# Softmax sums taken from columns of ones between the value columns, and states built by pairs of heads

## The edit

The value tile VP holds a one after each value column, so that one matmul of 32 weight columns gives 16 value sums and 16 exponential sums, interleaved by partition; the two quads of a half use banks 6 and 7. ScalarE copies each bank to QV and issues transfers: the sums go to a compact tile ZC (64 partitions x 64), the values are packed into QV. VectorE inverts ZC (and multiplies by the terrace mix in layer 0), SyncE writes it to DRAM, ScalarE issues two broadcasting reads back over QV, and VectorE multiplies. The states use weighted values instead of weighted keys, by pairs of heads: seven pieces for each half, each of four matmuls into groups of 32 partitions; VectorE masks the small result into a stage, and SyncE sorts it into KVB with eight transfers. The EARLIER offsets are all new, the modelled steps are changed to match, and host-side weight orders follow. In the program's first turn the FP4 input also waits for weight transposes.

```diff
+STATE_PIECES = ((0, 1, 3), (0, 4, 3), (0, 7, 1), (1, 3, 3), (1, 6, 2), (2, 5, 3), (3, 7, 1))
+def values_of(VP, chunks, heads):
+    return VP[:, chunks, heads, :].rearrange("p c j (s x) -> p (c j s) x", x=2 * DH + 1)[:, :, 0:2 * DH:2]
...
-        WK = sb("WK", [P, 2, T])
-        VP = sb("VP", [P, NC, 8, 64])
+        WV = sb("WV", [P, 2, 3 * P])
+        VP = sb("VP", [P, NC, 8, 2 * (2 * DH + 1)])
...
+        QV = sb("QV", [P, 2, T])
+        ZC = sb("ZC", [2 * NC * NSEG, SEG])
+        z_rows = nc.dram_tensor("z_rows", (2, 2, 2, 4, T), F32).ap()
...
 # SyncE
+                            for p in range(8):
+                                pair = slice(32 * (p // 2), 32 * (p // 2) + 32)
+                                sp.dma_start(KVB[p:P:8, :, pair], state_stage(half)[p * DH:(p + 1) * DH]).then_inc(state_in.sem, 16)
...
+                            sp.wait_ge(*inverted[L].at(now, half + 1))
+                            sp.dma_start(z_rows[L, half].rearrange("s j (k n) -> (s j k) n", n=SEG), ZC[:, :]).then_inc(inverse_out[L].sem, 16)
...
 # TensorE: state(half, m)
-                        for c in range(chunks):
-                            mm = pe.matmul(d[:, r, :], WK[:, n % 2, c * P:(c + 1) * P], v_plain(VP, c, half),
-                                           start=(c == 0), stop=(c == chunks - 1))
+                        weighted = WV[:, n % 2, 0:count * P].rearrange("p (r j s e) -> p r j e s", r=count, j=4, s=2)
+                        for j in range(4):
+                            mm = pe.matmul(slot(now, key)[32 * j:32 * j + 32, 32 * (r - 1):32 * (r - 1 + count)],
+                                           KTM[:, c, half * P + 32 * j:half * P + 32 * j + 32], weighted[:, :, j, :, :],
+                                           start=(m == 0), stop=(m == LAST_PIECE), skip_group_check=True)
...
 # TensorE: values0 (values1 likewise)
-                        for bank in (6, 7):
-                            for j in range(4):
-                                wt = VP[:, c, 4 * half + j, 32 * s:32 * s + 32] if bank == 6 else ONE[:, 32 * s:32 * s + 32]
-                                mm = pe.matmul(ps[32 * j:32 * j + 32, bank, c * P:c * P + w], wt, E0[:, i % E0_RING, j, 0:w],
-                                               start=(s == 0 and c == 0), stop=(s == 1 and c == NC - 1), skip_group_check=True)
+                        for j in range(4):
+                            mm = pe.matmul(ps[32 * j:32 * j + 32, 6 + s, c * P:c * P + w], VP[:, c, 4 * half + j, 32 * s:32 * s + 32],
+                                           E0[:, i % E0_RING, j, 0:w], start=(c == 0), stop=(c == NC - 1), skip_group_check=True)
...
 # ScalarE: a new stream
+                    def closing(L):
+                        for q in range(4):
+                            half, s = q // 2, q % 2
+                            yield ("cp", L, q)
+                            act.wait_ge(*pv_done[L].at(now, 4 * (q + 1)))
...
+                            if half == 1:
+                                act.wait_ge(*y_ready[L].at(now, 1))
...
+                            act.activation(QV[:, s, :], ps[:, 6 + s, :], ACT.Copy).then_inc(sums_copied[L].sem, 1)
+                            yield ("zc", L, q)
+                            act.wait_ge(*sums_copied[L].at(now, q + 1))
+                            if half == 1:
+                                act.wait_ge(*inverse_out[L].at(now, 16))
+                            act.dma_start(ZC[32 * s:32 * s + 32, :], QV[1 - s:P:32, s, :]).then_inc(divisors_in[L][s].sem, 16)
+                            if s == 1:
+                                act.wait_ge(*divisors_in[L][0].at(now, 16 * (half + 1)))
+                                act.dma_start(QV[1:P:2, 0, :], QV[1:P:2, 1, :]).then_inc(packed[L].sem, 16)
+                                yield ("rd", L, half)
+                                act.wait_ge(*inverse_out[L].at(now, 16 * (half + 1)))
+                                act.wait_ge(*divisors_in[L][1].at(now, 16 * (half + 1)))
+                                act.wait_ge(*packed[L].at(now, 16 * (half + 1)))
+                                for head in range(2):
+                                    act.dma_start(QV[head:P:2, 1, :], z_rows[L, half, head].unsqueeze(1).to_broadcast([4, DH, T]))                                        .then_inc(inverse_in[L].sem, 16)
...
 # VectorE: closing(L)
-                            yield from linked(dve.reciprocal(rd[:, :], ps[:, 7, :]), ("C", L, half, 1))
+                            for src in range(2):
+                                dve.wait_ge(*divisors_in[L][src].at(now, 16 * (half + 1)))
+                            ins = dve.reciprocal(ZC[:, :], ZC[:, :])
+                            if L == 0:
+                                yield from linked(ins, ("C", L, half, 1))
+                                ins = dve.tensor_tensor(ZC[:, :], ZC[:, :], tw[0:2 * NC * NSEG, :], ALU.mult)
+                            ins.then_inc(inverted[L].sem, 1)
+                            yield ("C", L, half, 2 - L)
+                            dve.wait_ge(*inverse_in[L].at(now, 32 * (half + 1)))
...
-                            dve.tensor_tensor(KVB[:, 1:4, :], d[:, 1:4, :], bd[:, :].unsqueeze(1).to_broadcast([P, 3, P]), ALU.mult)
-                            dve.tensor_tensor(KVB[:, 4:8, :], d[:, 4:8, :], bd[:, :].unsqueeze(1).to_broadcast([P, 4, P]), ALU.mult)\
+                            dve.tensor_tensor(state_stage(half), d, bd[:, 0:32].unsqueeze(1).to_broadcast([P, NSEG - 1, 32]), ALU.mult)\
...
 # GpSimd: keys()
-                                pool.tensor_tensor(dst, keys, wts, ALU.mult).then_inc(wk_ready.sem, 1)
+                                pool.tensor_tensor(dst, values, wts, ALU.mult).then_inc(wk_ready.sem, 1)
```

More of the change, by code:

```diff
@@ L270, in attention @@
             self.add("ACT", parts, ("mxc", L, q), 0.5, [("PE", ("mx", L, q))], frees=("mx", L, q))
-            self.add("SP", parts, ("rows", L, q), 0.3, [("ACT", ("mxc", L, q))], late=2.4)
+            self.add("SP", parts, ("rows", L, q), 0.3, [("ACT", ("mxc", L, q))], late=2.8)
             if L == 0:
@@ L296, in attention @@
-            self.add("DVE", f"close{L}", ("C", L, h, 1), 0.62, [("DVE", ("C", L, h, 0))])
+            self.add("DVE", f"close{L}", ("C", L, h, 0), 0.45, [("ACT", ("zc", L, q))])
             if L == 0:
[L298 to L307, removed]
@@ new lines, in attention @@
+                self.add("DVE", f"close{L}", ("C", L, h, 1), 0.15, [("DVE", ("C", L, h, 0))])
+            self.add("SP", f"close{L}", ("zo", L, h), 0.1, [("DVE", ("C", L, h, 1 - L))], late=2.4)
+            self.add("ACT", f"close{L}", ("rd", L, h), 0.1, [("SP", ("zo", L, h))], late=4.0)
+            self.add("DVE", f"close{L}", ("C", L, h, 2 - L), 0.6, [("ACT", ("rd", L, h))] + ([("PE", ("o", 0, NC - 1))] if L == 1 else []))
+            if L == 0:
+                self.add("DVE", f"close{L}", ("C", L, h, 3), 0.6, [("DVE", ("C", L, h, 2)), ("ACT", ("linc", h))])
+                for m, (c, r, count) in enumerate(STATE_PIECES):
+                    n = len(STATE_PIECES) * h + m
+                    self.add("POOL", "keys", ("wk", n), 0.19 + 0.12 * count, [("ACT", ("wTc", q - 1)), ("ACT", ("wTc", q))]
+                             + ([("PE", ("kv", *divmod(n - 2, len(STATE_PIECES))))] if n >= 2 else []))
+                    self.add("PE", "kv", ("kv", h, m), 0.25, [("POOL", ("wk", n))], 1 if m == 0 else 0)
+                self.add("DVE", "state", ("ks", h), 0.3, [("PE", ("kv", h, LAST_PIECE))], frees=("kv", h))
+                self.add("SP", "state", ("kb", h), 0.6, [("DVE", ("ks", h)), ("PE", ("lin", h - 1))], late=4.0)
+                self.add("PE", "kv", ("lin", h), 1.6, [("SP", ("kb", h))], 1)
+                self.add("ACT", "lin", ("linc", h), 0.75, [("PE", ("lin", h))], frees=("lin", h))
@@ L430, in plan @@
                 owner[KW_BANK], taken[KW_BANK] = None, done[s]
-            if engine == "PE" and s.name[0] not in ("V", "kw") and (s.name[0] != "kv" or s.name[2] == NSEG - 1):
+            if engine == "PE" and s.name[0] not in ("V", "kw") and (s.name[0] != "kv" or s.name[2] == LAST_PIECE):
                 self.fills.append(s.name if s.name[0] != "kv" else s.name[0:2])
@@ L675, in build @@
         max_rows_in = [[Signal(f"max_rows_in_stack{L}_{q}", 3 * 16, (1, 3)[L]) for q in range(4)] for L in (0, 1)]
-        sums_read = pair("value_sums_read", 2)
-        y_ready = Signal("attention_out_ready", 2, 1)
+        sums_copied = pair("value_sums_copied", 4)
+        divisors_in = [[Signal(f"divisors_gathered{L}_{s}", 2 * 16, (1, 3)[L]) for s in range(2)] for L in (0, 1)]
+        packed = pair("values_packed", 2 * 16)
+        inverted = pair("divisors_inverted", 2)
+        inverse_out = pair("inverses_out", 2 * 16)
+        inverse_in = pair("inverses_spread", 2 * 2 * 16)
+        y_ready = pair("attention_out_ready", 2)
+        state_in = Signal("states_by_feature", 2 * 8 * 16, 1)
```

(117 more changed lines are left out.)

87 lines of the change are left out of this document (41 added, 46 removed), and 35 rows, old and new, of the table EARLIER.

## The computation

```python
# layer 0, attention (its input is a layer norm of x)
att_t = softmax(where(causal & own_or_previous_segment, q @ k.T / sqrt(16), -inf))
out_t = att_t @ v
att = softmax(where(causal, q @ k.T / sqrt(16), -inf))
pcs = (att * exp(index_decays)).sum(over the rows of a segment)
w = scan over segments(carry * mega + pcs), exclusive; w = w / (w.sum(-1) + 1e-5)
kv = einsum('bhrs,bshd,bshe->brhde', w, k, v)        # one state per segment and head
out_lin = einsum('brlhd,brhde->bhrle', q_of_segment, kv)
x = x + (tw * out_t + (1 - tw) * out_lin) @ Wc.T     # tw = sigmoid(terrace_mix)
x = x + fp4_mlp(layernorm(x))
# layer 1, attention with LoRA weights and ALiBi
x = x + (softmax(q @ k.T / sqrt(16) + alibi + mask) @ v) @ Wp.T
x = x + 0.5 * (fc2(silu(fc1(layernorm(x)))))
```

## Baseline

| | before |
|---|---|
| time, median of 3 runs | 1859.98 us (1859.21 to 1867.35) |
| profiled execution: time, span | 1860.58 us, 1858.6 us |
| TensorE busy (PE) | 1682.2 us, 91% |
| TensorE weight loads (PEld, beside PE) | 989.5 us, 53% |
| VectorE (DVE) | 1492.0 us, 80% |
| ScalarE (ACT) | 850.1 us, 46% |
| GpSimd (POOL) | 364.3 us, 20% |
| mean granted TensorE clock | 0.956 |
| DMA packets | 76260, 75.67 MB |

### One profiled run, no edit

The page is one execution under the profiler, slowest core; times in us unless marked ns, Lnnn a source line. Parts: engine busy times, 40 slices in busy tenths (PEclk is TensorE's granted clock), DMA queues, the critical chain, the costliest instruction groups (busy, mean ns, idle before and its releaser), DMA issues. The chain is left out here.

```text
span 1858.6 us, 33929 instructions
## 1 busy us (share of the span) xinstructions
PE 1682.2 (91%) x12272; PEld 989.5 (53%) x12272; DVE 1492.0 (80%) x3952; ACT 850.1 (46%) x2043; POOL 364.3 (20%) x646
## 2 busy tenths in 40 slices
PE   4787887998999999998999989998999989997987
PEld 1354445554575556654575545654565545755634
DVE  6899787978888788978889688878889887786743
ACT  2643282437625365436625276344634366243231
POOL 2151013211122022120222021220221101320020
PEclk9799888998999999998999989999999989999998
DMA  9403305140322312150332202341321402300500
GB/s 198 62 24 61 42 5 79 20 51 13 47 48 35 46 35 34 29 68 13 48 47 36 35 25 36 48 54 28 47 36 33 50 13 36 48 2 0 81 2 12
DMA packets 76260, 75.67 MB, mean 41 GB/s; under 512 B 8575, under 2 KB 74543, under 8 KB 76079
## 3 DMA queue, kind: packets, MB, share of 16 engines
q1 hardware_dynamic: 63422, 60.92, 24.3%
q10 hardware_dynamic: 12672, 12.58, 2.2%
HBM read 17.77 MB, written 4.19 MB: 12 GB/s over the span
## 5 line engine op out<-in xcount | busy, mean ns | idle before, releaser
L863 PE MATMUL ps<-ST 111*128 111x256 bf16 (+7 forms) x1024 | 265.2, 319 | 55.5 <-ACT E L1248 35.3
L1248 ACT ACTIVATE E<-ps,NM 128x256 f32<-128x256 f32 (+3 forms) x512 | 258.7, 514 | 85.1 <-DVE NM L1561 57.8
L1554 DVE TENSOR_REDUCE BM<-ps 128x8 f32<-128x512 f32 (+2 forms) x384 | 228.0, 594 | 29.5 <-PE ps L864 27.2
L1605 DVE TENSOR_REDUCE TM<-ps 128x1 f32<-128x384 f32 (+3 forms) x384 | 210.3, 593 | 43.8 <-PE ps L864 43.1
L1280 ACT ACTIVATE E<-ps 128x1024 f32<-128x1024 f32 (+3 forms) x256 | 170.2, 702 | 143.3 <-PE ps L968 83.2
L1824 POOL TENSOR_SCALAR_AFFINE_SELECT E<-E 128x512 f32<-128x512 f32 x128 | 85.3, 666 | 765.4 <-ACT E L1266 765.4
L1834 POOL TENSOR_SCALAR_AFFINE_SELECT E<-E 128x256 f32<-128x256 f32 x256 | 126.1, 498 | 519.3 <-ACT E L1280 517.7
L864 PE MATMUL ps<-M,idb 128*128 128x128 bf16 x1024 | 209.5, 231 | 0.0
L863 PEld LDWEIGHTS ps<-ST 96*128 96x128 bf16 (+1 forms) x1024 | 104.4, 103 | 185.0 <-ACT E L1248 67.5
L1104 PE MATMUL ps<-WgT,hTB 128*128 128x352 f32 x512 | 164.5, 469 | 0.6 <-ACT hTB L1176 0.5
L1646 DVE RECIPROCAL rd<-ps 128x512 f32<-128x512 f32 x32 | 107.3, 3352 | 37.3 <-PE ps L983 20.8
(11 more groups left out here) (181 smaller groups left out, 3047.1 us busy)
## 6 DMA issues: line engine op xcount, KB each, us to landing
ST<-PT SPq DMA_DIRECT2D x384, 128.0 KB, 6.0
xn_keys<-in_x ACTq DMA_DIRECT2D x8, 512.0 KB, 3.9
xA<-in_x ACTq DMA_DIRECT2D x8, 512.0 KB, 3.8
out<-xC ACTq DMA_DIRECT2D x8, 512.0 KB, 2.9
ST<-MXT SPq DMA_DIRECT2D x192, 4.0 KB
w<-in_fc_q SPq DMA_DIRECT2D x2, 1024.0 KB
Wqkv<-in_wqkvT SPq DMA_DIRECT2D x2, 768.0 KB, 5.2
xB<-in_fc_s SPq DMA_DIRECT2D x2, 512.0 KB, 3.6
```

Source lines behind the costliest of these rows:

```text
L863: pe.matmul(d, ST[0:K, 0, p, c * P:(c + 1) * P], ST[0:K, 1, p, 0:w], start=True, stop=False)
L1248: ins = act.activation(E[:, i % 4, jj, 0:w], slot(now, key)[:, n * T // 2:n * T // 2 + w], ACT.Exp, bias=NM[:, i % 4, jj:jj + 1], accum_ou ...
L1554: return bm, counted(dve.tensor_reduce(bm, d.rearrange("p a (g n) -> p a g n", n=SEG), X, ALU.max))
L1605: dve.tensor_reduce(TM[:, c, positions], d, X, ALU.max, negate=True).then_inc(frees(now, key), 1)
```

## A guess before measuring

TensorE was taken to bound the kernel; losing some 207 us of work (26 per element), at share 0.93, saves about 137 us in middle turns plus 15 at the ends: 1860 - 152 = 1708 us, between 1645 and 1785.

## On the chip

Run time went up by 3.4%.

The changed kernel took 1924.98 us (median of 4 runs, 1918.23 to 1932.73) against 1861.97 us before (4 runs, 1859.21 to 1867.35): a ratio of 1.0336, 95% interval 1.0289 to 1.0384.

A forecast was written before the change was run, and what follows sets the result against it.

The forecast's parts named there:

- Mostly behind other elements' work: In each half's closing, transfer waits run mostly behind other elements' work; TensorE's share drops from 0.96 to about 0.93.
- The size of the latency: In each closing's chain of three transfers, one of 128 KB lands after 6.0 us; a half waits some 18 us.
- strongest way to the other side: ScalarE waits in program order, stalling exponentials and TensorE; half of 576 us exposed gives about 1958 us; slower chance 0.07.
- 157.2 us of ones matmuls: On TensorE, all matmuls from the ones tile go away: 92.8 + 64.4 = 157.2 us.
- 50 us of states: On TensorE, states cost 76.2 us; as 112 pieces of four matmuls, 15 to 28 us remain, about 50 saved.
- TensorE's clock: In the middle stretch of 220.00 us TensorE's granted clock was 0.97; the forecast named no change to it.
- VectorE and ScalarE: VectorE loses about 14 us per element, reciprocals falling from 107.3 to 15; ScalarE gains 64 copies, 40 us, with room.
- The arithmetic as a whole: Middle stretch 199 us, not 220; about 137 us saved in middle turns, perhaps 15 at the ends: 1708 us.

## Looking back

### Why the prediction was wrong

**The main cause.** The change put a chain of transfers (gather, write out, spread back; packing beside it) around VectorE's inversion in each of 32 halves (8 elements, 2 layers, 2 halves of 8 heads), and engines that run in program order stand for its links. Without the closing transfers the same kernel took 1804.07 us; with them 1924.98 us: 121 us, more than the measured loss of 63 us. In the traces, TensorE's standing still grew by 79 us through them (225.0 to 304.4 us), and its busy time, at a lower clock, by 43 us (1577.1 to 1619.9 us). Put together link by link, all else in the same order (the sort is SyncE's eight transfers a half that put the new state pieces in place):

| what is there | us | step |
|---|---|---|
| neither state sort nor closing transfers | 1788.4 | |
| with the sort of the states | 1804.1 | +16 |
| with five transfers a half that nobody awaits | 1799.5 | -5, beside the row above |
| with the gathers, VectorE waiting for them | 1821.9 | +18, beside 1804.1 |
| with write-out, packing and spreads issued, ScalarE and SyncE waiting in order, the result unread | 1882.2 | +60 |
| with VectorE waiting for the spread inverses: the change | 1925.0 | +43 |

The first two rows are single runs. Taken as ratios to the kernel before that was measured beside each, and put on 1860 us, the steps are +16, -9, +13, +62 and +41 us. Issues and traffic of about this number and size cost nothing that can be told from noise, so the 60 us are, by what is left over, waits of the issuing engines. The run in which SyncE issues packing and spreads and ScalarE waits for neither took 1889.63 us, 35 us less than the change, with the whole chain still there; TensorE's waits for ScalarE's copy of the row maxima fell in it from 24.3 to 0.7 us. How the 60 us split between ScalarE and SyncE was not measured. The 43 us are VectorE's wait and what stands behind it; VectorE's idle time before the two products was 43.0 + 12.3 us in the trace.

Point by point:

- **"Mostly behind other elements' work".** This is the step that failed. The transfers were forecast to cost some TensorE share, 0.96 to 0.93; it fell to 0.88 in a middle stretch of 220 us, and came back to 0.94 without the closing transfers. The size of the latency was about right: forecast were 18 us for a half (576 us in all, by 6.0 us a transfer), and from the issue of the second gather to VectorE's product it was 11.0 to 31.1 us, 19.6 in the median. What the forecast put at almost nothing is who stands during it: ScalarE's program has unrelated copies and exponentials behind its waits, and TensorE waits for them. In one middle turn a wait of 5.20 us on ScalarE stopped TensorE for 4.61 us, and the 10.70 us after it ran at half the clock. The prediction named this as its strongest way to the other side, at 1958 us, and gave slower 0.07.
- **157.2 us of ones matmuls.** This size was wrong. It added the busy times of two groups, but matmuls of the values and of the ones overlapped, and the time of both lines together is less than the sum of their groups. Windows of the whole execution, of these lines alone, give the union (the first number behind the length): before, first layer 1 and then layer 0,

```profile
0.00:1858.60 1858.60, 163.19 (x2048) 53.48 (x2048) 0.96 0.27 41
```

```profile
0.00:1858.60 1858.60, 100.95 (x2048) 58.11 (x2048) 0.96 0.27 41
```

  and after, in the same order:

```profile
0.00:1924.30 1924.30, 93.98 (x1024) 23.31 (x1024) 0.90 0.30 47
```

```profile
0.00:1924.30 1924.30, 62.26 (x1024) 24.71 (x1024) 0.90 0.30 47
```

  That is 264.1 us before and 156.2 after: 108 us saved, not 157.
- **50 us of states.** They gave 35 (76.2 to 41.0), because a reading was wrong. The estimate of 15 to 28 us left came from 0.25 us for a quartet of matmuls, 64.4 us / 256. But the trace holds two records for each of these float32 matmuls: the program issues 8 x 16 x 4 = 512 with the ones tile in layer 0, the row counts 1024. So there were 128 quartets at 0.50 us, and the same working gives 30 to 56 us; 41.0 lies in it. With both corrections TensorE lost about 143 us of work, not 207.
- **TensorE's clock.** The forecast kept the clock as it was. The mean fell from 0.956 to 0.904; by estimate, with levels of 1.0 and 0.5, that is 2 x (1 - 0.956) x 1858.6 = 164 us at half clock before and 2 x (1 - 0.904) x 1924.3 = 369 us after. TensorE's busy time fell by 62 us where 143 us of work had gone. That the other 81 us come from the lower clock is argued from this, not shown by a run. It is only in part the closing transfers' doing: without them the clock was 0.929, without the state sort as well 0.934 (236 us at half clock by the same estimate), and the attention scores' matmuls, which nobody changed and which took 265.2 us before and 290.0 after, still took 283.9 without them. Why the clock stayed low there is open.
- **VectorE and ScalarE.** Right: VectorE fell by 124 us (forecast 8 x 14 = 112), and the 64 new copies on ScalarE took 38.4 us (40 forecast). TensorE was the busiest engine before and after, and what these two terms are worth by themselves was not measured.
- **The new order.** The new offsets are not the fault: with the old ones the changed kernel took 1995.10 us. An order made with the wait for the first gather in its model, which the scheduler lacks, was not tried, so part of the loss may be the order's.
- **The arithmetic as a whole.** Without any of the new transfers the kernel took 1788.42 us, 69 us less than before. The forecast of 1708 us was 80 us too low even then; the 64 us of TensorE work counted too much (207 - 143) would make up most of that, and the lower clock the rest, but no run separates the two. The waits added 137 us more.

### What to carry to other kernels

A transfer that replaces a little vector work is cheap only if no engine with other work stands for it: price it by what comes next in the program of the engine that waits, and not by the bytes or the issue. Here 35 us came back when SyncE instead of ScalarE issued the dependent transfers, so try that where results must cross partitions through DMA. To put each issue in the program where its condition has long been met is the natural next step; it was not tried here. Nor was it tried to give the scheduler such a wait as a duration, so that it can place other work before it. Before adding busy times of groups on TensorE, read the union of their lines (188.8 us summed were 163.19 here), and count the matmuls in the program, not the records.

### What the runs showed of the hardware that was not expected

- The same transfer does not always land equally fast: the packing (128 KB, issued by ScalarE) landed after 2.0 us at best, 2.1 in the median and 6.5 at worst, the 16 KB write-out of ZC (issued by SyncE) after 1.7, 1.8 and 8.8 us. An 8 KB gather issued just behind twelve 128 KB transfers of another engine held its waiting engine for 5.20 us.
- 160 more transfers on ScalarE's queue did not lengthen the kernel when nothing waited for them (1799.52 against 1804.07 us); in the changed kernel the issue of such a transfer took 0.53 to 0.56 us in the median.
- One stop of TensorE of 4.61 us was followed by 10.70 us at a granted clock of 0.50, although TensorE was busy in all of it.
- A float32 matmul left two records in the trace: 512 matmuls with the ones tile in a layer gave 1024, 448 of the new states 896.
